# A four-layer conditional residual kernel: the order of work ahead of its attention loop is rewritten

## Chip, core and metric

The kernel runs on one core of a Trainium2 chip, as one program written by hand for the five engines (TensorE, VectorE, ScalarE, GpSimd, SyncE), each with its own instruction stream, joined by semaphores. The metric is the device time in microseconds (us) of one execution; the median of three runs is given.

## What is computed

All numbers are fp32. There are 32 sequences of 32 tokens with 256 channels, and four layers, each added to its input:

```
x = x + einsum('bct,bcd->bdt', x, L0_weights[cond])            # layer 0: tokens of each sequence mixed by a gathered 32x32 matrix
x = x + x @ W1.T + (x @ A[i].T) @ Bm[i].T * scalings[i]        # layer 1: shared weights, a gathered low-rank adapter
x = x + attention(x)                                           # layer 2: below
x = x + x @ W3[e] + b3[e]                                      # layer 3: one gathered expert per sequence
```

Layer 2 projects q (8 heads of 32), k and v (4 heads), normalises and rotates q and k by position, and writes the new k and v rows of each sequence into a paged cache: a table names the block of 16 positions, and a length names where the new tokens start. Where two sequences write the same place, one writer counts. Then each token attends to the last 128 positions of its sequence as the table sees them, new rows included, and the result is projected by Wo.

## The kernel before

**Layout.** A tile is 128 rows, four sequences of 32 tokens; there are 8 tiles. The work has a *front*, which handles all sequences at once, and a *loop* of 43 steps `n`, which is software-pipelined over the 32 sequences: step n takes the scores of sequence n+1 (TensorE, line 1167), masked maximum (VectorE, 948), exponential (ScalarE, 707), and then for earlier sequences normalisation (937), turned probabilities (1183), value products (1200, 1211), the Wo projection (1224), layer 3 (1232, 1237) and the result (983). Keys of four sequences are turned together (1145, 1152).

**The cache.** The cache is far larger than what is read. For every sequence, 11 blocks are fetched; three *units* of 128 blocks cover all. `load_blocks(i)` (GpSimd, 437) gathers 1 MB, keys or values of one unit, by the table entries `tab_i`. `permute(i)` (ScalarE, 582) reorders it into `window[u]`, and `write_window` (SP, 350) writes the unit, 2 MB, as rows of 256 floats (a position's keys and values) into a scratch tensor `kv_rows` in DRAM. The new rows, `kvn`, are written to the same tensor (365). Then GpSimd gathers for each sequence the 128 main rows (`gather_a`, into `kvA` or `blkp`) and for each four sequences 128 tail rows (`gather_b`), by row numbers `rowA` and `rowB`. Sequences 0 to 10 need unit 0, 11 to 22 unit 1, the others unit 2.

**Row numbers.** Which rows of the window are replaced by new ones is found by comparing table entries: `broadcast_blocks` and `count_overwrites` and `find_new_rows` (TensorE, 1020 to 1038) and single VectorE steps between them (870 to 912). The table of 176 candidate rows of each sequence is then shifted by the bits of its start, in four stages of three GpSimd instructions (459 to 468), turned by TensorE (`turn_rows`, 1088) and cast on VectorE (919 to 922). Each VectorE `step` and GpSimd `link` waits for its own result before the next.

**Keys and queries.** `compose` (1040) folds layer 1 into the projection weights, so that k, v and q come from x1, the output of layer 0, and from the adapter's narrow product `xaT`. `project_kv(v, i)` makes keys (v=0) or values (v=1) of four tiles; ScalarE keeps them (`keep_k` with squares, `keep_v`). A `norm_rotate` part on VectorE has five pieces: sums of squares, scaling by the root (the root itself on ScalarE, `root_k`, `root_q`), cosines, sines, and the addition of halves. There are two parts of k with four tiles each and four parts of q with two tiles each; three of the q parts run inside the loop (`Q_PARTS`, at n = 0, 1, 4 to 7 and 8 to 11). `layer1(k)`, four products of 128x512, makes layer 1's own output, all inside the loop, the first behind scores(0).

**Order.** Every engine takes its instructions in the written order, so an instruction that waits holds all that stands behind it. Three orders matter. GpSimd paces its DMAs: a block load waits for the load two before, a main gather for the gather two before:

```
if i >= 2:
    pool.wait_ge(s_bl[i - 2], 16)       # load_blocks
if b >= 2:
    pool.wait_ge(s_kvA[b - 2], 16)      # gather_a
```

Four loads are issued in the front, two (unit 2) behind the first eight main gathers. SP writes window 0, then the new rows (when the rotated keys and the values are there), then window 1; it waits for the first eight main gathers, writes window 2, and then issues the expert weights of layer 3. ScalarE's order in the front is the mix copies, x1 copies, table casts, weights, permutes 0 and 1, the sine table, keys with permute 2, values, permute 3, queries; permutes 4 and 5 stand in the loop at n = 3 and 4 (`LAST_UNIT`).

All inputs but one constant block are loaded by SP, in the order constants, x, Wk, Wv, W1, Wq, adapters, small tables, Wo. The mixing weights of layer 0 are gathered by GpSimd into `kvn` (406), turned on VectorE (827) and copied into `mix`; then TensorE mixes (1009).

## Time and profile before

| | |
|---|---|
| median of 3 runs | 160.25 us (160.22 to 161.3) |
| the profiled execution | 158.52 us, of it 156.7 us from the first to the last instruction (the span) |
| busy in the span | TensorE 128.7 us (82%), VectorE 100.3 (64%), ScalarE 94.7 (60%), GpSimd 81.9 (52%) |
| chain that ended last | TensorE 59%, DMA 12%, VectorE 7%, ScalarE 6%, SP's queue 6%, issue 6% |
| moved by DMA | 32.57 MB, 208 GB/s in the mean |
| granted TensorE clock | 0.967 of full speed in the mean |

PE is TensorE, DVE VectorE, ACT ScalarE, POOL GpSimd, SP SyncE; a name with q (SPq) is the engine's instruction queue as it issues DMAs. Times count from the first instruction. Since all engines share one dependency chain, busy shares say little here; the places where an engine idles and what released it say more.

### The profile page before, as it was taken

The page shows a single profiled execution, that of the slowest core. Times are in us where ns is not written, and L with a number is a line of the kernel's source. Part 1 is how long each engine was busy: PE and PEld are TensorE (multiplying, and loading weights), DVE is VectorE, ACT ScalarE, POOL GpSimd, SP SyncE. Part 2 cuts the span into 40 slices and gives each one's busy share as a digit, 9 for nine tenths or more (in the row PEclk, how much of TensorE's full clock was granted, in tenths as well). Part 3 has the DMA queues.
Part 4 walks back from the last instruction along what each step waited for, and adds up shares of the span by engine and source line. Part 5 has one row for each costly group of instructions (what it writes and reads, how often), then busy time and mean ns, then how long its engine had stood idle before and what let it go on. Part 6 is the DMA issues. An engine that isn't in the chain of part 4 may idle for free.

```text
span 156.7 us, 4257 instructions
## 1 busy us (share of the span) xinstructions
PE 128.7 (82%) x1414; PEld 89.4 (57%) x1414; DVE 100.3 (64%) x376; ACT 94.7 (60%) x288; POOL 81.9 (52%) x121
## 2 busy tenths in 40 slices
PE   0026989999899926997589998799999998999973
PEld 0016875999689812344254573576766565575651
DVE  0758844698527513277567394988888689888421
ACT  3006569775726575268795872777968695766110
POOL 2757126068740667716986076848858665323000
PEclk9999999999999997799956999999999999999999
DMA  4892988960596233691339966787978778365741
GB/s 93 298 276 57 310 282 305 443 293 17 203 453 206 53 108 86 208 407 45 85 107 366 304 203 190 232 248 235 270 217 219 231 203 235 115 190 154 194 138 36
DMA packets 21728, 32.57 MB, mean 208 GB/s; under 512 B 5162, under 2 KB 18730, under 8 KB 20682
## 3 DMA queue, kind: packets, MB, share of 16 engines
q1 hardware_dynamic: 18602, 20.34, 41.1%
q0 software_dynamic: 2960, 11.67, 23.1%
q10 hardware_dynamic: 144, 0.30, 0.6%
q8 instruction: 11, 0.18, 0.4%
q14 instruction: 11, 0.09, 0.2%
HBM read 23.91 MB, written 8.39 MB: 206 GB/s over the span
## 4 chain that ended last, share of the span: by engine, by line
PE 59%; DMA 12%; DVE 7%; issue 6%; ACT 6%; SPq 6%; POOL 1%; DVEq 0%; POOLq 0%
PE bank L1167 5%; PE bank L1060 5%; PE bank L1071 5%; PE bank L1237 5%; PE bank L1084 5%; DMA kvn<-in_L_cond_weights,cond_i 4%; PE bank L1183 4%; PE bank L1224 4%; PE bank L1009 3%; DMA blkp<-kv_rows,rowA 3%; PE bank L1200 3%; PE bank L1232 3%; DMA We<-in_L_cond_W 3%; ACT blkp L591 2%; PE bank L1044 2%
## 5 line engine op out<-in xcount | busy, mean ns | idle before, releaser
L707 ACT ACTIVATE pr<-S,nb 128x160 f32<-128x160 f32 x64 | 27.0, 429 | 6.9 <-DVE nb L948 6.9
L948 DVE CUSTOM_DVE_ANT_0 S<-bank,mask 128x160 f32<-128x160 f32 x64 | 18.0, 317 | 14.4 <-PE bank L1167 13.5
L937 DVE TENSOR_SCALAR pr<-pr,ri 128x128 f32<-128x128 f32 x64 | 25.8, 448 | 1.1
L495 POOL DMA_INDIRECT kvA<-kv_rows,rowA x16 | 15.8, 988 | 15.0 <-DMA kvA<-kv_rows,rowA 10.0
L495 POOL DMA_INDIRECT blkp<-kv_rows,rowA x16 | 16.2, 1014 | 12.7 <-DMA blkp<-kv_rows,rowA 5.8
L1167 PE MATMUL bank<-KT,QT 32*64 32x160 f32 x256 | 18.3, 330 | 2.6 <-DVE nb L948 1.6
L526 POOL TENSOR_TENSOR prB<-pr,ri 128x64 f32<-128x64 f32 x32 | 10.3, 323 | 13.7 <-DVE ri L933 13.4
L694 ACT COPY PTA<-bank 128x256 f32<-128x256 f32 x32 | 11.8, 368 | 5.2 <-PE bank L1183 5.1
L1183 PE MATMUL bank<-cst,pr 128*128 128x128 f32 x64 | 13.3, 290 | 0.2
L1167 PEld LDWEIGHTS bank<-KT,QT 32*64 32x64 f32 x256 | 7.8, 134 | 9.8 <-issue 5.3
L707 ACT ACTIVATION_READ_ACCUMULATOR pr<-S,nb 128x1 f32 x64 | 12.5, 195 | 0.0
L1060 PE MATMUL bank<-x1T,W1T 128*128 128x512 f32 x16 | 10.6, 801 | 0.0
L545 ACT ACTIVATE nat<-cst,hi 128x160 f32<-128x160 f32 x24 | 10.4, 433 | 0.0
L997 PE MATMUL bank<-cst,nat 128*128 128x128 f32 x12 | 2.3, 324 | 9.8 <-DMA nat<-in_L_cond_Wv 9.8
L1183 PEld LDWEIGHTS bank<-cst,pr 128*128 128x128 f32 x64 | 7.4, 143 | 4.6 <-issue 4.1
L1071 PE MATMUL bank<-WkvT,x1T 128*128 128x128 f32 x64 | 9.9, 277 | 0.0
L1224 PE MATMUL bank<-oT,WoT 128*128 128x128 f32 x64 | 9.3, 288 | 0.5 <-DVE oT L966 0.5
L1084 PE MATMUL bank<-WqT,x1T 128*128 128x256 f32 x32 | 8.3, 382 | 0.6 <-ACT BQ L540 0.6
L1071 PEld LDWEIGHTS bank<-WkvT,x1T 128*128 128x128 f32 x64 | 8.5, 192 | 0.5 <-issue 0.5
L1224 PEld LDWEIGHTS bank<-oT,WoT 128*128 128x128 f32 x64 | 7.7, 191 | 1.4 <-DVE oT L966 0.7
L983 DVE TENSOR_TENSOR nat<-bank,be 128x256 f32<-128x256 f32 x8 | 3.4, 421 | 7.0 <-PE bank L1237 7.0
L562 ACT COPY mix<-xaT 32x128 f32<-32x128 f32 x4 | 1.6, 410 | 9.8 <-DVE xaT L827 9.7
(206 smaller groups left out, 302.2 us busy)
## 6 DMA issues: line engine op xcount, KB each, us to landing
We<-in_L_cond_W SPq DMA_DIRECT2D x16, 256.0 KB, 4.4
kvn<-in_L_cond_W SPq DMA_DIRECT2D x16, 256.0 KB, 3.5
kv_rows<-blkp SPq DMA_DIRECT2D x1, 2048.0 KB, 9.2
kv_rows<-blk SPq DMA_DIRECT2D x1, 2048.0 KB, 7.4
kv_rows<-blkp SPq DMA_DIRECT2D x4, 512.0 KB, 5.3
xin<-in_x SPq DMA_DIRECT2D x2, 512.0 KB, 5.1
kv_rows<-kvn SPq DMA_DIRECT2D x2, 512.0 KB, 2.8
be<-in_L_cond_b SPq DMA_DIRECT2D x32, 32.0 KB
```

What stands on the lines that cost most here:

```text
L495: pool.indirect_dma_start(out=kvA(b, slice(0, 2 * KV)), out_offset=None, in_=written(b), in_offset=bass.IndirectOffsetOnAxis(ap=rowA[:, b: ...
L545: act.activation(dist(g)[:, j, :], C("iota", P, 0, KEYS), ACT.Square, bias=hi[:, B4 * g + j:B4 * g + j + 1]) \
L694: act.copy(dst, bank[5 + seq % 2][:, 0:2 * P].rearrange("p (u r) -> p u r", u=2)).then_inc(s_pts, 1)
L707: act.activation(pr[:, n // B4 % 2, u, n % B4, :], S[:, n % 2, u, :], ACT.Exp, bias=nb[:, n % 4, u:u + 1], scale=-1.0, accum_out=rs[:, n % ...
L937: ts(e_, e_, ri[:, n % 8, u:u + 1], None, ALU.mult).then_inc(s_pn, 1)
L948: dve.tensor_tensor_reduce(S[:, n % 2, u, :], bank[2 + (2 * n + u) % 3][:, 0:KEYS], mask[:, n, :], -SCALE, 3e38, ALU.add, ALU.min, nb[:, n ...
L1060: mm(o[:, :], W1T[:, kc, oc * P:(oc + 1) * P], x1T[:, kc, 512 * h:512 * h + 512], start=(kc == 0), stop=False)
L1071: mm(o, x1T[:, kc, tile], WkvT[:, kc, w], start=(kc == 0), stop=False)
L1084: mm(o, x1T[:, kc, t * P:(t + 1) * P], WqT[:, kc, :, :].rearrange("p s c -> p (s c)"), start=(kc == 0), stop=False)
L1167: i_ = mm(bank[2 + i % 3][GS * T * k:GS * T * k + GS * T, 0:KEYS], QT[h, g, j, :], KT[h, g % 2, j, :], start=True, stop=True)
L1183: i_ = tr(bank[5 + seq % 2][:, u * P:(u + 1) * P], src, ident)
L1224: i_ = mm(bank[7][:, oc * P:(oc + 1) * P], WoT[:, s, oc * P:(oc + 1) * P], oT[:, g % 2, :, s, :], start=(s == 0), stop=(s == GS - 1))
```

## The change

It rewrites the order of the front and moves work between engines.

- Loads: W1 is loaded ahead of x; the adapters, the small tables, the expert numbers and Wo are issued by ScalarE instead of SP, behind its constant block.
- `load_blocks` has no pacing, and all six loads are issued one behind the other in the front. The fifth load lands in `QT` instead of `kvn`, and `keep_q(0)`, which overwrites it, waits for permute 4.
- `project_kv(i)` makes keys and values of two tiles together; `keep_kv(t)` copies both and squares the keys.
- The four shift stages of the row numbers run on VectorE, two instructions each, behind the rotation tables of k and ahead of the first k part; the bit steps now stand behind the writers' validity.
- The q parts are two of four tiles; the first runs in the front, the second at n = 1 to 4.
- ScalarE's front holds permutes 2 to 5, eight distances and the squares in a new order; layer1(0) and keep_x2(0) move ahead of turn_ka(0).
- SP writes windows 0 and 1 ahead of the new rows; window 2 still waits for the first eight main gathers.
- `gather_a` has no pacing, and `gather_b(g)` goes ahead of its four main gathers.

The core of the diff:

```diff
@@ sync
             sp.dma_start(cst[:, 0:cols.early], consts[:, 0:cols.early]).then_inc(s_cst0, 16)
+            sp.dma_start(nat[:, :, 0, :], W1.rearrange("(c p) d -> p c d", p=P)).then_inc(s_w1, 16)
...
             write_window(0, 1)
+            write_window(1, 1)
+
             for h in range(2):
                 sp.wait_ge(s_kready, h + 1)
-                sp.wait_ge(s_vk, h + 1)
...
-            write_window(1, 1)
@@ gpsimd
             def load_blocks(i):
                 u, kv = LOADS[i]
-                if i >= 2:
-                    pool.wait_ge(s_bl[i - 2], 16)
...
-            for i in range(4):
+            for i in range(6):
                 load_blocks(i)
...
             def gather_a(b):
-                if b >= 2:
-                    pool.wait_ge(s_kvA[b - 2], 16)
+                if b % B4 == 0:
+                    gather_b(b // B4)
...
-            for i in (4, 5):
-                load_blocks(i)
@@ scalar
+            act.dma_start(natA[:, :], A1.rearrange("n r d -> (n r) d")).then_inc(s_ab, 16)
...
+            act.dma_start(nat[:, :, 3, :], Wo.rearrange("(c p) d -> p c d", p=P)).then_inc(s_wo_l, 16)
...
+            def keep_kv(t):
+                act.wait_ge(s_kvp, t + 1)
+                b_ = bank[1 + t][:, :].rearrange("p (j c) -> p j c", j=2)
+                act.copy(kvn[:, 2 * t:2 * t + 2, :], b_).then_inc(s_kvk, 1)
+                act.activation(ksq[:, 2 * t:2 * t + 2, :], b_[:, :, 0:KV], ACT.Square).then_inc(s_kvk, 1)
...
+            keep_kv(0)
+            keep_kv(1)
+            permute(2)
+            root_k(0)
+            keep_kv(2)
+            permute(3)
+            keep_kv(3)
+            act.wait_ge(s_cst0, 16)
+            distances(0)
+            keep(5, WqT[:, :, :, :].rearrange("p k s c -> p k (s c)"), square(0))
+            keep(5, BQ[:, :], bank[5][:, 0:D])
+            root_k(1)
+            permute(4)
+            keep_qn(0)
+            distances(1)
+            keep_qn(1)
+            root_q(0)
+            permute(5)
+            keep(6, W1T[:, :, :], square(1))
+            keep(7, BT[:, :], bank[2][:, 0:D])
+            keep(8, WoT[:, :, :], bank[3][:, :].rearrange("p (c o) -> p c o", c=2))
+            keep_qn(2)
+            keep_qn(3)
+            root_q(1)
...
+            keep_q(0)
+            keep_q(1)
+            keep_x2(0)
             keep_ka(0)
             keep_kb(0)
@@ vector
+            a, w = 1, WROWS
+            for k in (3, 2, 1, 0):
+                w -= 1 << k
+                step(tt(rows[:, 2, 0:w], rows[:, a, (1 << k):(1 << k) + w], rows[:, a, 0:w], ALU.subtract))
+                step(stt(rows[:, 1 - a, 0:w], rows[:, 2, 0:w], bits[0:B, k:k + 1], rows[:, a, 0:w], ALU.mult, ALU.add))
+                a = 1 - a
+            assert a == 1
+            dve.sem_inc(s_rowf, 1)
...
+                if 1 <= n <= 4:
+                    q_part[1][n]()
@@ tensor
+            pe.wait_ge(s_ab, 48)
             for kc in range(KC):
                 i_ = tr(bank[3][:, kc * P:(kc + 1) * P], natA[:, kc * P:(kc + 1) * P], ident)
             i_.then_inc(s_wt, 1)
+            turn_square(0, nat, 2, [(s_kvw, 32)])
             turn_square(2, nat, 1, [(s_qw, 16)])
+            mix_down(0)
+            mix_down(1)
...
             broadcast_blocks()
             down(0)
-            count_overwrites()
             down(1)
             pe.wait_ge(s_wtA, 6)
-            project_kv(0, 0)
+            project_kv(0)
+            count_overwrites()
             find_new_rows()
...
+            project_kv(1)
+            project_kv(2)
+            turn_rows()
+            project_kv(3)
...
+            turn_q(0)
+            turn_q(1)
+            layer1(0)
             turn_ka(0)
             turn_kb(0)
             scores(0)
-            layer1(0)
```

VectorE's new order from the broadcast on is: writers and hits, both `scale_down`, validity, bit steps, norm scales, `rotations(1)`, row steps, k part 0, row casts, k part 1, `rotations(0)`, q part 0, `masks(0)`, the sums of q part 1, `masks(1)`, and the loop.

## Rows read from the trace of the kernel before

**Rows 1.** Timeline of TensorE, score products 0, 8, 16, 20: start us, us, what, count.

```profile
60.45 0.50 PE L1167 MATMUL bank<-KT,QT 32*64 32x160 f32 x8 [0.40 <-issue]
...
87.59 0.50 PE L1167 MATMUL bank<-KT,QT 32*64 32x160 f32 x8
...
108.53 0.50 PE L1167 MATMUL bank<-KT,QT 32*64 32x160 f32 x8
...
117.41 0.50 PE L1167 MATMUL bank<-KT,QT 32*64 32x160 f32 x8
```

**Rows 2.** Timeline of TensorE, front and first layer-1 products; brackets: idle before, releaser.

```profile
13.30 5.43 PE L1009 MATMUL bank<-mix,xin 128*128 128x128 f32 x32 [2.38 <-DVE mix L833]
...
20.09 1.97 PE L1044 MATMUL bank<-WkvT,nat 128*128 128x256 f32 x8 [0.70 <-issue]
...
27.19 0.61 PE L1071 MATMUL bank<-WkvT,x1T 128*128 128x128 f32 x4
...
29.96 1.59 PE L1037 MATMUL bank<-wr,hit 96*32 96x16 f32 x22
...
44.73 1.03 PE L1084 MATMUL bank<-WqT,x1T 128*128 128x256 f32 x4
...
46.02 1.03 PE L1084 MATMUL bank<-WqT,x1T 128*128 128x256 f32 x4
...
60.88 3.63 PE L1060 MATMUL bank<-x1T,W1T 128*128 128x512 f32 x4
...
66.80 1.98 PE L1060 MATMUL bank<-x1T,W1T 128*128 128x512 f32 x4
```

**Rows 3.** Windows: stretch, length, busy us of each engine, granted clock, DMA.

```profile
56.00:60.00 4.00, 0.29 (x1) 0.14 (x1) 0.69 (x1) 2.88 (x6) 2.59 (x4) 1.00 0.27 91
62.00:64.00 2.00, 2.00 (x3) 0.75 (x3) 1.25 (x2) 0.64 (x4) 1.54 (x2) 0.50 0.25 70
```

**Rows 4.** Timeline of ScalarE: first mix copies, permute 4.

```profile
12.37 1.71 ACT L562 COPY mix<-xaT 32x128 f32<-32x128 f32 x4 [9.72 <-DVE xaT L827]
...
75.94 1.90 ACT L591 COPY blkp<-kvn 128x2048 f32<-128x2048 f32 x1
```

**Rows 5.** Chain that ended last: start us, us, what.

```profile
3.52 6.61 DMA kvn<-in_L_cond_weights,cond_i
...
57.69 1.28 ACT L666
...
92.27 3.97 DMA We<-in_L_cond_W
```

**Rows 6.** Timeline of SP, the longest of its early issues.

```profile
8.20 3.12 SPq L343 DMA_DIRECT2D adp_i<-in_itok_B  x1
```

**Rows 7.** Timeline of VectorE: first bit step, last norm scale, k's last addition, a scaling.

```profile
19.57 0.18 DVE L870 TENSOR_TENSOR sel<-slot,cst 32x32 f32<-32x32 f32 x1
...
21.59 0.18 DVE L887 TENSOR_SCALAR ns<-ns 128x32 f32<-128x32 f32 x1
...
40.83 0.41 DVE L812 TENSOR_TENSOR kvn<-ksq,ksn 128x256 f32<-128x256 f32 x1
...
48.69 0.69 DVE L799 TENSOR_TENSOR blk<-blk,rstd 128x512 f32<-128x512 f32 x1
```

**Rows 8.** Timeline of GpSimd: loads 2 and 3, last row step, first gather.

```profile
21.55 0.93 POOL L442 DMA_INDIRECT blk<-in_L_cond_k_blocks,tab_i  x1 [5.37 <-DMA blk<-in_L_cond_k_blocks,tab_i]
...
24.38 0.94 POOL L442 DMA_INDIRECT kvA<-in_L_cond_v_blocks,tab_i  x1 [1.90 <-DMA blk<-in_L_cond_v_blocks,tab_i]
...
41.80 0.52 POOL L465 TENSOR_TENSOR rows<-rows 32x161 f32<-32x161 f32 x1
...
44.93 1.06 POOL L495 DMA_INDIRECT kvA<-kv_rows,rowA  x1 [2.61 <-DMA kv_rows<-kvn]
```

**Rows 9.** Groups of GpSimd by form: busy us, mean ns, idle before, releaser.

```profile
L483 POOL DMA_INDIRECT kvB<-kv_rows,rowB x4 | 3.8, 944 | 1.2 <-issue 1.2
```

**Rows 10.** DMA issues: queue, count, median us from issue to landing.

```profile
kvA<-kv_rows,rowA POOLq DMA_INDIRECT x16, 2.8
```

More of the change, by code:

```diff
@@ L562, in _ @@
                     act.copy(dst, src).then_inc(s_mixA, 1)
[L563 to L570 removed]
+            keep(1, AT[:, :, :], bank[3][:, 0:D].rearrange("p (c o) -> p c o", c=KC))
+            keep(2, WkvT[:, :, :], square(0))
             act.wait_ge(s_wt, 3)
@@ L773, in _ @@
             dve.sem_inc(s_tidx, 1)
+            dve.wait_ge(s_w1, 16)
+            dve.wait_ge(s_cst, 16)
+            for oc in range(KC):
+                w_ = nat[:, oc, 0, oc * P:(oc + 1) * P]
+                tt(w_, w_, ident, ALU.add).then_inc(s_w1i, 1)
             def masks(g):
@@ L833, in _ @@
                     cp(*mix_part(h, q)).then_inc(s_mix, 1)
-            dve.wait_ge(s_w1, 16)
-            for oc in range(KC):
-                w_ = nat[:, oc, 0, oc * P:(oc + 1) * P]
-                tt(w_, w_, ident, ALU.add).then_inc(s_w1i, 1)
-            dve.wait_ge(s_adp, 32)
+            dve.wait_ge(s_adp, 16)
+            dve.wait_ge(s_scal, 16)
             step(cp(amask[:, :], adp_i[:, :]))
@@ L1132, in _, with turn_q @@
             i_.then_inc(s_wt, 1)
+            project_q(2)
+            project_q(3)
+            def turn_q(i):
+                pe.wait_ge(s_qready, i // 2 + 1)
+                for j in range(2):
+                    for c in range(GS):
+                        i_ = tr(bank[Q_BANK[i]][:, j * D + c * P:j * D + c * P + P],
+                                qn[:, 2 * i + j, c * KV:(c + 1) * KV], ident)
+                i_.then_inc(s_qtr, 1)
             def turn_ka(g):
```

254 lines of the change are left out of this document (86 added, 168 removed).

## Prediction

> **What bounds the kernel now.** I read the chain that ended last, then the starts of the score products on TensorE, and only then engine by engine. The score products divide the run in three [rows 1]. The *front* lasts until scores(0) at 60.45 us. From scores(0) to scores(8) goes 27.14 us, from scores(8) to scores(16) 20.94 us; then eight sequences take 2 × 8.88 us = 17.76 (scores(16) to scores(20) is 8.88), and from scores(16) to the end of the span, 156.7, are 48.2 us. So the *early loop* is slow: its 48.1 us hold sixteen sequences that cost about 35.5 at the later pace. Its known extras are four layer-1 products (1.98 us for four matmuls and, by proportion, a little under 1.0 for two more, 2.9 each; the first took 3.63 instead of 1.98 [rows 2], at a granted clock of 0.50, the 1.2 GHz level, after TensorE had done 0.29 us of work in 4 us [rows 3]), ScalarE's two permutes of 1.90 us each [rows 4], and a wait of 3.97 us for expert weights, which SP could issue only behind the third window [rows 5]. In the front the chain runs through the gather of the mixing weights, then almost wholly through TensorE.
>
> **The front, part by part.** All times after the change are estimates from the rows; I lay the new order of each engine on them.
>
> *Start.* ScalarE idles for 9.72 us ahead of 12.37 [rows 4], and its ten new or old DMA issues go there with the first table load (another table load took 1.28 [rows 5]). On SP one of these issues took 3.12 us [rows 6]; most others are far shorter. If one is that long, all end by about 11 and cost nothing; if three are, ScalarE starts some 2.5 us late. I take nothing, since SP's ring was loaded with the big loads and ScalarE's is not. A gain is excluded: ScalarE has nothing earlier to do. The two identity additions of W1, moved ahead on VectorE, fill its wait for the weights gather.
>
> *Composition.* TensorE's mixing ends at 13.30 + 5.43 = 18.73. Before, the composition began at 20.09; six transposes stood between, and a 0.70 wait [rows 2]. These transposes now come ahead of the mixing, in TensorE's idle time, so composition starts at 18.7: 1.36 us gained. Before, projections began at 27.19; now the second "down" product ends near 25.9. A tile of 256 columns takes 46.02 − 44.73 = 1.29 [rows 2], so one project_kv of two tiles takes 2.6; eight tiles cost what sixteen half tiles cost, and nothing is gained by the regrouping itself. The first project_kv ends at 28.6; count_overwrites now stands behind it instead of between the downs. VectorE then has the valid rows at about 29.3.
>
> *Row numbers.* VectorE now works off its bit steps only behind that point. They took from 19.57 to 21.77, 2.2 us [rows 7], which was hidden ahead of the broadcast and is now on the path; the rotation tables of k take 0.9 more. TensorE's row search, 1.59 [rows 2], is covered by these. Then ten row steps of up to 176 elements (512 elements take 0.69, 256 take 0.41 [rows 7], so about 0.32, and 0.03 from step to step; 0.3 and 0.4 are the bounds, I take 0.35): 29.3 + 2.2 + 0.9 + 3.5 = 35.9. On GpSimd the rows were ready at 42.32 [rows 8]: 6.4 us gained, of which little survives, because the new keys are later (next).
>
> *Keys.* The first k half starts behind the rows: sums 0.7, root 0.3, rotation 3.4 (three instructions of 512 elements, two of 256, a short reciprocal, the gaps), ready at 40.2. The row casts follow until 41.2, then the second half's sums; its root waits on ScalarE behind project_kv(3)'s keeps, four distances (1.4) and the two copies of the composed q weights, until about 43. Queued behind that wait on VectorE is all of q. Second half ready at 46.4. Before it was ready at 41.24 [rows 7]: 5.2 us later. Before, the first gather followed 3.7 us later, at 44.93 [rows 8]. Window 1's 2 MB now stand ahead of the new rows in SP's queue, from about 39.8, and should have drained by 46.4; I keep the 3.1 to 3.7 us, so gathers start at 49.5 to 50.1. With the tail gather first, one per 0.944 + 0.3 = 1.25 [rows 9], the fourth main gather is issued by 55.7 and lands 2.8 later [rows 10], at 58.5.
>
> *Queries.* The q weights are kept at 42.7, project_q(0) and (1) end at 47.9, before 48.8. ScalarE does permute 4 (1.90), keeps, distances(1), keeps: 48.9. Sums of 1024 elements are about 1.23 (0.69 + 2 × 0.27): root at 50.5, rotation of four tiles about 5.5, ready at 56.0. Permute 5 sits on ScalarE beside this. Then one mask group 0.5, sums 1.23, root, exponential table 1.28 + 0.2 [rows 5]: 59.5. ScalarE still owes four q copies, keep_x2(0) and the K copies, while TensorE does layer1(0) and the turns (56.9 to 60.4; its gathers landed at 58.5, so 2 us of room). **scores(0) at 62.4, 1.9 us later than before.**
>
> *Loads.* GpSimd was released by the first load at 21.55 and by the second at 24.38 [rows 8], so one after the other they land 2.83 apart: 21.5, 24.4, 27.2, 30.0, 32.9, 35.7, the later ones perhaps 3 us later because window 0 is written beside them. ScalarE needs them at 22.6, 24.4, 34.3, 37.7, 43.0 and 50.5, and the window that permute 4 awaits is written by about 38: room of 5 us or more from the third on. Unpaced gathers cost GpSimd nothing: before, it was held in their place.
>
> **The loop.** scores(0) to scores(8): TensorE has eight score products (0.45, 3.6), three layer-1 products (2.9, 8.6), turns of keys (1.8), of probabilities and value products (1.9): 15.9. Waits for K copies that stand on ScalarE behind keep_x2 add about 1.3: 17.2. VectorE's second q half, four pieces of 1.3 to 1.6 at n = 1 to 4 beside 1.2 of its own work, lies under the layer-1 products at n = 1 and 3. So scores(8) at 79.6, before 87.59. The permutes are gone from here; SP writes window 2 once the first eight main gathers have landed, at about 64.6, and the experts follow, done long before layer3(0). scores(8) to scores(16) then goes at the later pace, 17.8 instead of 20.94. The remaining 48.2 I leave as they are.
>
> Sum: 62.4 + 17.2 + 17.8 + 48.2 = 145.6. TensorE idles 1.7 us before layer1(0), and again before scores(0); the low stretch shown followed 4 us of near idling [rows 3]. I count one, by 3.63 − 1.98 = 1.65, with nothing and two as bounds: span 147.3. The medians of the runs stand 160.25 − 156.7 = 3.55 above the span (the profiled execution itself took 158.52): **151 us**. This case's own range is 147 to 154.
>
> **The rivals.**
>
> A. *The third queue delays the mixing weights.* Their gather took 6.61 us [rows 5], and the front hangs on it. The small loads now run from ScalarE at that same time; if the gather gets a third of the turns instead of half, some 4.6 of its 6.6 us become 6.9. The new order also wants Wq and both adapter loads before the mixing starts. Plus 2.3: 153.3. For it: TensorE stood waiting for the mix. Against: the same bytes were in flight then, on one queue. The Trainium skill (DMA: Bandwidth & Descriptors, "Queues, rings and completion order") says that each DMA engine takes turns among the queues that have work; by it the delay would be near the full 2.3, where an estimate by bytes alone gives none. No run so far shows three queues at work together.
>
> B. *The rows become the bound.* The new rows are queued behind window 1 and land only after 53, or the gathers are slower than 1.25 apart; then the first keys land at 62.5 and scores(0) is at 66: 155.
>
> C. *No low clock and shorter hand-overs*, 146 to 148.
>
> D. *Slower than before: the six loads share instead of following each other.* Then all land together, near 35.7, the time of the sixth. ScalarE's permute 0 stands in order ahead of the sine table, the square roots and all k and q copies, so everything behind 22.6 moves by 13: 164. It turns slower than before when the second load lands 9 us late, at 33.5. Against it: the first two loads did not land together. For it: never more than two were in flight.
>
> E. *The change doesn't speed the loop.* If the early loop was slow because of VectorE and the clock, and not the permutes and experts, only one layer-1 product leaves it: 62.4 + 24.3 + 20.9 + 48.2 + 3.55 = 159.4. For it: VectorE still has q pieces there. Against: the permutes alone are 3.8 us there [rows 4], and the chain names the weights [rows 5].
>
> **Chances.** Forecast 0.52, A 0.12, B 0.13, C 0.08, E 0.06, D 0.09. A measurement here tells 1% from no change. Faster by over 1% are the forecast, A, C and nearly all of B: 0.83; within 1%, E and the end of B: 0.07; slower by over 1%, D and what adds up with it: 0.10. Range for 8 in 10: 146 (C) to 158 (B with A and a second low stretch), leaving out E, D and the ends.
>
> **What would show it.** Right: rows ready at 35 to 37 on VectorE; scores(0) between 60 and 64; no wait of ScalarE for a load; no expert wait in the chain; scores(8) near 80 and scores(16) near 98. Wrong: ScalarE idle ahead of permute 0 or 1 (D); the first mix copies after 13 (A); TensorE waiting for the main gathers ahead of scores(0) (B); scores(0) to scores(16) still over 42 us (E). What would most likely make the sum wrong is the row of VectorE and ScalarE steps between 29 and 62 us, where some thirty hand-overs are each taken at 0.05 to 0.1 us.

## The result, and the profile after

The median is 147.53 us over 10 executions (145.47 to 149.32), against 160.15 us (158.43 to 162.15) of the kernel before on the same chip: a ratio of 0.9168, 95% interval 0.9117 to 0.9219. The profiled execution took 147.12 us, its span 145.3, its mean granted clock 0.988. In some executions of most kernels the time is over 1.5% above that kernel's shortest, so ratios leave these out (medians keep them, and stand alone where too few others are left), and two of the profiled executions below, third unit late and version 2, are such, so that what is read from them counts only where another kernel shows it too.

The timeline of TensorE, score products 0, 8, 16 and 20, answers to [rows 1] (start us, us, engine, line, operation, count, idle before).

```profile
62.85 0.76 PE L1164 MATMUL bank<-KT,QT 32*64 32x160 f32 x12 [0.40 <-issue]
...
80.57 0.50 PE L1164 MATMUL bank<-KT,QT 32*64 32x160 f32 x8
...
97.62 0.50 PE L1164 MATMUL bank<-KT,QT 32*64 32x160 f32 x8
...
106.25 0.50 PE L1164 MATMUL bank<-KT,QT 32*64 32x160 f32 x8
```

The front is 2.4 us longer; layer1(0), which it now holds, is 0.8 us of that (score product 0 comes at 62.02 with layer1(0) behind it, below), and the rest goes with keys and queries that are ready later. From scores(0) to scores(8) the loop takes 17.72 us instead of 27.14, from scores(8) to scores(16) 17.05 instead of 20.94, from there to the end 47.7 instead of 48.2. So the early loop gave all of the gain, 13.3 us of a span that is 11.4 shorter.

TensorE's front, same view, answers to [rows 2].

```profile
13.30 4.93 PE L994 MATMUL bank<-mix,xin 128*128 128x128 f32 x32
18.07 1.89 PE L1029 MATMUL bank<-WkvT,nat 128*128 128x256 f32 x8
...
24.90 1.03 PE L1055 MATMUL bank<-WkvT,x1T 128*128 128x256 f32 x4
...
28.22 1.59 PE L1022 MATMUL bank<-wr,hit 96*32 96x16 f32 x22 [0.47 <-DVE wr L855]
...
55.59 1.09 PE L1126 MATMUL bank<-cst,blk 128*128 128x128 f32 x8 [2.14 <-DVEq L797]
56.52 3.38 PE L1045 MATMUL bank<-x1T,W1T 128*128 128x512 f32 x4
59.69 1.26 PE L1046 MATMUL bank<-xaT,BT 128*128 128x512 f32 x2
...
64.79 1.98 PE L1045 MATMUL bank<-x1T,W1T 128*128 128x512 f32 x4
```

The mixing still starts at 13.30, the composition follows it at 18.07 without the transposes, and everything down to the queries runs about 1 us ahead of the forecast. TensorE then stands 2.14 us for the rotated queries, turns them, and runs layer1(0) at half clock (granted clock 0.50, the 1.2 GHz level), 3.38 us where the next one takes 1.98. The windows show the clock (length, busy us of TensorE, its weight loads, VectorE, ScalarE, GpSimd, granted clock, DMA share, GB/s). They answer to [rows 3]; this is the only such stretch from 40 us on, and it lies ahead of the loop, where the kernel before had one from 60 to 66 and another from 78 to 86 us.

```profile
54.00:56.00 2.00, 0.41 (x4) 0.41 (x5) 1.82 (x4) 0.97 (x2) 1.68 (x2) 1.00 0.40 104
56.00:58.00 2.00, 2.00 (x10) 1.06 (x9) 1.86 (x3) 0.70 (x2) 1.39 (x3) 0.69 0.30 92
58.00:60.00 2.00, 2.00 (x4) 0.97 (x3) 0.00 (x0) 1.99 (x6) 1.70 (x2) 0.50 0.44 127
```

ScalarE answers to [rows 4]: its first mix copies came 0.46 us earlier, and the permutes have left the loop; none waits for a load.

```profile
11.91 1.71 ACT L549 COPY mix<-xaT 32x128 f32<-32x128 f32 x4 [2.01 <-DVE xaT L808]
...
21.61 3.73 ACT L578 COPY blkp<-blk 128x2048 f32<-128x2048 f32 x2
...
41.77 1.90 ACT L578 COPY blkp<-QT 128x2048 f32<-128x2048 f32 x1
...
49.89 1.88 ACT L578 COPY blkp<-We 128x2048 f32<-128x2048 f32 x1
```

VectorE answers to [rows 7]: the mixing weights in hand, first bit step, last row step, last addition of k.

```profile
9.68 0.18 DVE L807 TENSOR_SCALAR kvn<-kvn 32x32 f32<-32x32 f32 x1 [0.52 <-DMA kvn<-in_L_cond_weights,cond_i]
...
28.09 0.17 DVE L856 TENSOR_TENSOR sel<-slot,cst 32x32 f32<-32x32 f32 x1
...
34.62 0.38 DVE L894 SCALAR_TENSOR_TENSOR rows<-rows,bits 32x161 f32<-32x161 f32 x1
...
44.72 0.42 DVE L794 TENSOR_TENSOR kvn<-ksq,ksn 128x256 f32<-128x256 f32 x1
```

GpSimd answers to [rows 8]: the first gather starts 4.2 us later than before, and the gathers go one behind the other.

```profile
49.12 1.06 POOL L463 DMA_INDIRECT kvB<-kv_rows,rowB  x1 [26.02 <-DMA kv_rows<-kvn]
50.49 1.97 POOL L475 DMA_INDIRECT kvA<-kv_rows,rowA  x1 [0.30 <-issue]
52.76 0.95 POOL L475 DMA_INDIRECT kvA<-kv_rows,rowA  x1 [0.30 <-issue]
```

### The profile page after: what moved, and what is told of

It is laid out like the page before. It is cut to its first block, busy times and chain, and to the rows that moved or that the text cites. A ratio compares the mean times of both kernels' runs of the same rounds, so it can differ in the third digit from the quotient of the medians.

```text
span 145.3 us, 4133 instructions
## 1 busy us (share of the span) xinstructions
PE 123.5 (85%) x1366; PEld 85.6 (59%) x1366; DVE 96.0 (66%) x370; ACT 93.4 (64%) x288; POOL 75.2 (52%) x109
## 4 chain that ended last, share of the span: by engine, by line
PE 63%; SPq 11%; DVE 8%; DMA 7%; ACT 5%; issue 4%; DVEq 0%
PE bank L1164 7%; PE bank L1045 6%; PE bank L1055 5%; PE bank L1180 5%; DMA nat<-in_L_cond_Wv 5%; PE bank L1221 4%; PE bank L1197 4%; PE bank L1234 4%; SPq L376 3%; PE bank L994 3%; DMA kvn<-in_L_cond_W 3%; PE bank L1068 3%; PE bank L1046 3%; SPq L373 2%; PE bank L1002 2%
## 5 line engine op out<-in xcount | busy, mean ns | idle before, releaser
L924 DVE TENSOR_SCALAR pr<-pr,ri 128x128 f32<-128x128 f32 x64 | 21.4, 377 | 1.1
L475 POOL DMA_INDIRECT kvA<-kv_rows,rowA x16 | 18.4, 1149 | 4.3 <-issue 4.3
L463 POOL DMA_INDIRECT kvB<-kv_rows,rowB x4 | 4.3, 1086 | 26.8 <-DMA kv_rows<-kvn 26.0
L502 POOL TENSOR_TENSOR prB<-pr,ri 128x64 f32<-128x64 f32 x32 | 9.5, 297 | 16.4 <-DVE ri L920 16.2
L1164 PE MATMUL bank<-KT,QT 32*64 32x160 f32 x256 | 16.3, 319 | 1.8 <-ACT KT L662 1.0
L1164 PEld LDWEIGHTS bank<-KT,QT 32*64 32x64 f32 x256 | 7.1, 130 | 7.4 <-issue 4.8
L531 ACT ACTIVATE nat<-cst,hi 128x160 f32<-128x160 f32 x24 | 10.4, 434 | 0.0
L1045 PE MATMUL bank<-x1T,W1T 128*128 128x512 f32 x16 | 9.3, 714 | 0.0
L1080 PE MATMUL bank<-cst,natA 128*128 128x128 f32 x2 | 0.7, 434 | 10.1 <-DMA natB<-in_L_cond_Bm 10.1
L1055 PE MATMUL bank<-WkvT,x1T 128*128 128x256 f32 x32 | 8.4, 386 | 0.0
L1068 PEld LDWEIGHTS bank<-WqT,x1T 128*128 128x128 f32 x32 | 5.9, 190 | 2.1 <-ACT BQ L526 1.4
## 6 DMA issues: line engine op xcount, KB each, us to landing
kv_rows<-blkp SPq DMA_DIRECT2D x1, 2048.0 KB, 12.9
```

Of the source, the lines that this page charges most:

```text
L475: pool.indirect_dma_start(out=kvA(b, slice(0, 2 * KV)), out_offset=None, in_=written(b), in_offset=bass.IndirectOffsetOnAxis(ap=rowA[:, b: ...
L531: act.activation(dist(g)[:, j, :], C("iota", P, 0, KEYS), ACT.Square, bias=hi[:, B4 * g + j:B4 * g + j + 1]) \
L924: ts(e_, e_, ri[:, n % 8, u:u + 1], None, ALU.mult).then_inc(s_pn, 1)
L1045: mm(o[:, :], W1T[:, kc, oc * P:(oc + 1) * P], x1T[:, kc, 512 * h:512 * h + 512], start=(kc == 0), stop=False)
L1055: mm(o, x1T[:, kc, t * P:(t + 1) * P], WkvT[:, kc, :], start=(kc == 0), stop=False)
L1068: mm(o, x1T[:, kc, t * P:(t + 1) * P], WqT[:, kc, :, :].rearrange("p s c -> p (s c)"), start=(kc == 0), stop=False)
```

## The experiments

The four lengths of every kernel, read from TensorE's timeline as above, tell where an edit acts. us; "Half clock" names the stretches, in windows of two us from 40 us to the last score product, in which the granted clock was below 1.00 and came down to 0.50.

| kernel | median | score 0 at | 0 to 8 | 8 to 16 | 16 to end | half clock |
|---|---|---|---|---|---|---|
| before | 160.15 | 60.45 | 27.14 | 20.94 | 48.2 | 60 to 66, 78 to 86 |
| changed | 147.53 | 62.85 | 17.72 | 17.05 | 47.7 | 56 to 62 |
| third unit late | 155.96 | 62.78 | 24.95 | 20.15 | 46.8 | 64 to 70, 78 to 86 |
| gathers paced | 156.93 | 62.74 | 24.31 | 17.29 | 51.2 | 64 to 70, 78 to 86, 118 to 124 |
| layer1(0) late | 151.27 | 62.02 | 22.99 | 16.96 | 47.2 | 56 to 68 |
| rows on GpSimd | 147.59 | 62.67 | 19.42 | 16.95 | 47.3 | 64 to 70 |
| small loads on SP | 148.58 | 63.74 | 17.73 | 17.05 | 47.2 | 56 to 62 |
| loads paced | 147.84 | 63.63 | 17.73 | 17.04 | 47.2 | 56 to 62 |
| before + third unit | 153.17 | 60.16 | 22.65 | 19.65 | 47.0 | 60 to 66 |
| before + no gather pacing | 159.06 | 60.52 | 27.19 | 20.26 | 48.0 | 60 to 66, 78 to 86 |
| before + both | 152.74 | 60.42 | 22.56 | 19.29 | 48.1 | 60 to 66 |
| version 1 | 147.93 | 62.49 | 19.32 | 16.95 | 47.2 | 62 to 68 |
| version 2 | 147.60 | 62.00 | 22.81 | 16.95 | 47.0 | 76 to 84 |
| version 3 | 147.46 | 59.84 | 19.56 | 17.40 | 47.1 | none |

### The third unit, taken out of the change and put alone into the kernel before

```diff
 # the changed kernel: third unit late again
-  flat(QT[:, :, :, :].rearrange("p n b c -> p n (b c)")), flat(We_own[...
+  flat(kvn[:, :, :]), flat(We_own[...
-  for i in range(6):
+  for i in range(4):
       load_blocks(i)
...
   for b in range(FIRST):
       gather_a(b)
+  for i in (4, 5):
+      load_blocks(i)
...
-  permute(4)
...
-  permute(5)
...
+  if n in (3, 4):
+      permute(n + 1)
```

> The changed kernel, with the third unit alone put back to its old place: loads 4 and 5 behind the first eight main gathers, permutes 4 and 5 in the loop at n = 3 and 4. Theory (the early loop was slow because of the third unit: two permutes of 1.9 us on ScalarE, and SP's expert weights behind the third window): 4 to 7 us longer than the changed kernel, span 149 to 152, ratio to the kernel before 0.94 to 0.96; scores(0) still at 61 to 63 us, scores(16) at 102 to 104 instead of 97.6, and a wait for expert weights in the chain again. Rival (the early loop was slow because of VectorE's q pieces and the layer-1 product): at most 1.5 us longer, span below 147.

Measured 155.96 us (153.49 to 156.71), 0.9698 of the kernel before (0.9365 to 1.0032; that one's median in this set was 162.19). The interval reaches 1, so the ratio alone doesn't tell this kernel from the one before. Against the changed kernel it is 8.4 us longer by the medians, more than the 4 to 7 expected. The front is the same, 62.78 us; the loss lies in the two stretches that the prediction had named, 7.2 us and 3.1 us in the profiled execution. That execution's span is 154.7 us and the shortest one's 151.4, so the two sizes together are too large by up to 3 us.

```diff
 # the kernel before: third unit early
-  flat(kvn[:, :, :]), flat(We_own[...
+  flat(QT[:, :, :, :].rearrange("p n b c -> p n (b c)")), flat(We_own[...
-  if i >= 2:
-      pool.wait_ge(s_bl[i - 2], 16)
...
-  for i in range(4):
+  for i in range(6):
       load_blocks(i)
...
+  permute(4)                             # behind keep(5, BQ); keep_q(0) waits for it
...
+  permute(5)                             # behind keep(7, BT)
...
-  if n in LAST_UNIT:
-      permute(4 + LAST_UNIT.index(n))
```

> The kernel before, with the third unit alone moved forward: six loads one behind the other, permutes 4 and 5 in ScalarE's front, the fifth load into the tile of the turned queries. Theory (third unit): 5 to 7 us shorter than the kernel before, ratio 0.955 to 0.97, with scores(0) within 0.7 us of its old 60.45. Rival (q pieces and layer 1): within 1.5 us of the kernel before, ratio above 0.99. If the two parts of the gain add up, this ratio and that of the opposite kernel should fill the whole step between 1 and 0.917.

Measured 153.17 us (151.29 to 154.89), against the same 162.19 a quotient of 0.944 without an interval. The surer number is that of the profiled executions: a span of 149.5 us against 156.7, 7.2 of the 11.4 us that the whole change takes off. So the third unit carries most of the change from this side, and 151.4 − 145.3 = 6.1 us or more of it from the other. Why is seen in a kernel that still has it late, the one before without gather pacing (below). Its waits of TensorE, behind score product 0 (engine, line, waited for, us in total, times, longest):

```profile
PE bank L1198 <- ACT PTA L692: 2.6, 2, 2.0
PE bank L1235 <- DMA We<-in_L_cond_W: 1.8, 1, 1.8
```

The 2.6 us are probabilities that stand on ScalarE behind the two permutes, the 1.8 the expert weights behind the window. In the kernel before itself the first wait is the same and the second is shorter:

```profile
PE bank L1200 <- ACT PTA L694: 2.6, 2, 2.0
PE bank L1237 <- DMA We<-in_L_cond_W: 0.6, 1, 0.6
```

Behind the stands for the probabilities the clock falls: 78 to 86 us runs low in each of the three kernels that permute in the loop. The prediction had the permutes and the weights, but not this third part.

### The pacing of the gathers, put back and taken out alone

```diff
 # the changed kernel: a gather waits for the one two before
+  if b >= 2: pool.wait_ge(s_kvA[b - 2], 16)
```

> The changed kernel with one part undone: a main gather waits again for the landing of the gather two before it. Theory (GpSimd's own 1.2 to 2 us for one gather sets the pace, and a gather lands 2.8 us after its issue): the wait holds a gather by at most 0.5 us, the score products from 2 on move by less than 0.5, the time is 147 to 148.3 us. Rival (the unpaced gathers are part of the gain, because the early loop consumes keys as they come): score product 8 comes 1.5 to 3 us later than 80.6, time 149 to 150.5 us.

Measured 156.93 us (155.79 to 158.57; the kernel before 160.58): 9.4 us lost, far over both expectations. GpSimd's timeline of that kernel, around the window's write:

```profile
67.29 1.91 POOL L477 DMA_INDIRECT kvA<-kv_rows,rowA  x1 [0.30 <-issue]
69.50 0.95 POOL L477 DMA_INDIRECT kvA<-kv_rows,rowA  x1 [0.30 <-issue]
73.64 1.42 POOL L477 DMA_INDIRECT kvA<-kv_rows,rowA  x1 [3.19 <-DMA kvA<-kv_rows,rowA]
```

The same place in its chain that ended last (start us, us, what):

```profile
67.29 6.09 DMA kvA<-kv_rows,rowA
73.64 1.42 POOL kvA L477
75.55 3.83 DMA kvA<-kv_rows,rowA
```

TensorE's timeline behind it:

```profile
77.86 0.33 PE L1144 MATMUL bank<-cst,kvA 128*128 128x128 f32 x1 [0.48 <-DMA kvA<-kv_rows,rowA]
79.43 0.47 PE L1144 MATMUL bank<-cst,kvA 128*128 128x128 f32 x1 [1.24 <-DMA kvA<-kv_rows,rowA]
79.69 0.64 PE L1182 MATMUL bank<-cst,pr 128*128 128x128 f32 x2
80.25 0.44 PE L1199 MATMUL bank<-PTA,kvA 128*32 128x64 f32 x8
80.63 0.81 PE L1166 MATMUL bank<-KT,QT 32*64 32x160 f32 x8
81.37 3.78 PE L1047 MATMUL bank<-x1T,W1T 128*128 128x512 f32 x4
```

One gather is issued at 67.29, 0.6 us behind the window's write (66.68 on SP, 2 MB), and lands 6.1 us later instead of 2.8 [rows 10]. The pace makes GpSimd stand 3.19 us for it, so the eleventh and twelfth gather go late, TensorE stands 1.7 us, and runs at half clock behind that. The same happens near 119 us. TensorE's waits for gathers are 2.4 us in all. Of the 6.6 us more from score 0 to 8, 1.7 are layer1(1) at half clock in place of layer1(0), as with the rows on GpSimd (19.42); the rest are these 1.7 us and the low clock behind them.

The late landing is not the pace's doing: in the changed kernel the two gathers issued at 65.35 and 67.39, beside the same write, land 5.9 and 6.1 us after their issue too. But there the next one goes without waiting for them, and TensorE waits for none. This step, from late landing to late issue, is what the pace adds.

```diff
 # the kernel before: the same wait taken out
-  if b >= 2: pool.wait_ge(s_kvA[b - 2], 16)
```

> The kernel before with one part of the change alone: its main gathers no longer wait for the landing of the gather two before. Theory (the wait decides only where keys come late and the loop is fast: before, the first gather goes at 44.9 instead of 49.1, and the loop stands for permutes and expert weights): the time stays within 1.5 us of the kernel before, 158.5 to 162 us. Rival (the wait costs the same wherever it stands, as the 9 us that it cost in the changed kernel): 150 to 154 us. Rival on the other side (more gathers in flight beside the third window's write and the expert weights delay these): 162 us or more.

Measured 159.06 us, ratio 0.9989 (0.9925 to 1.0053): nothing. The profile had 15.8 us of GpSimd waiting for its own gathers before (10.0 and 5.8), and none now; the engine waits for VectorE's reciprocals instead, 27.6 us against 13.4.

```diff
 # the kernel before with the third unit early (above), and
-  if b >= 2: pool.wait_ge(s_kvA[b - 2], 16)
```

> The kernel before with two parts of the change: the third unit written early (with the six loads that it needs) and the gathers not paced. The third unit alone gave 153.2 us and a span of 149.5, with 13 us of GpSimd waiting for its own gathers but none of TensorE. Theory (there the wait cost nothing yet, since the gathers started 4.4 us earlier): 151.5 to 153.5 us, span 148 to 150. Rival (the two together are the whole change): 147 to 148.5 us, span 145 to 146.5, score products 8 to 16 in 17.1 us instead of 19.7.

Measured 152.74 us (152.25 to 153.5), 0.9614 (0.9512 to 0.9716), within the theory's time, its span of 150.4 a little above. So the wait is free in the old front, with the third unit late or early, and costs 9 us in the new one. What differs, as far as the traces show, is the room that the gathers have: the new front issues the first main gather at 50.49 instead of 44.93 [rows 8]. With the third unit early in the kernel before, the pace makes GpSimd stand 2.27 us beside the window's write too, but the twelfth gather goes at 70.63 and lands 3.8 us later, 2.7 us before TensorE turns that group of keys at 77.09. In the paced new order it goes at 75.55, and TensorE is there first. No run moves the gathers alone.

### layer1(0) behind the first score product

```diff
-  layer1(0)                              # ahead of turn_ka(0)
   turn_ka(0); turn_kb(0); scores(0)
+  layer1(0)
```

> The changed kernel, with the first layer-1 product and its copy back behind scores(0). Theory (ahead of the keys it lies where TensorE would wait for the main gathers): scores(0) about 1 us earlier, then 2.9 to 4.5 us of product between scores(0) and scores(2), so in sum 2 to 3.5 us longer, ratio 0.93 to 0.94. Rival (TensorE's work is the same wherever it stands): within 0.7 us, ratio 0.912 to 0.922.

Measured 151.27 us (150.46 to 151.29), 0.9471 (0.9371 to 0.957). Score product 0 comes only 0.8 us earlier, since the keys behind the exponential table bound it, and the stretch to 8 is 5.3 us longer. Its timeline of TensorE:

```profile
61.14 0.47 PE L1150 MATMUL bank<-cst,kvB 128*128 128x128 f32 x1 [2.15 <-ACT KT L655]
62.02 0.81 PE L1165 MATMUL bank<-KT,QT 32*64 32x160 f32 x8 [0.40 <-issue]
62.76 3.78 PE L1046 MATMUL bank<-x1T,W1T 128*128 128x512 f32 x4
66.33 1.63 PE L1047 MATMUL bank<-xaT,BT 128*128 128x512 f32 x2
```

ScalarE's copy keep_x2(0) moved with it. The product runs at half clock in either place; ahead of the keys, 3.6 of its 4.4 us (56.52 to 60.95) lie in time in which TensorE waits anyway.

### The row steps back on GpSimd

```diff
-  step(tt(rows[:, 2, 0:w], ...)); step(stt(rows[:, 1 - a, 0:w], ...))     # VectorE, four stages
+  link(ptt(...)); link(pool.tensor_scalar(...)); link(ptt(...))           # GpSimd, four stages
```

> The changed kernel, with the eight shift steps of the row numbers back on GpSimd as twelve instructions; rows turned behind the composition of q and cast behind the second k half, as before. Theory (the gathers wait for the new keys and not for the row numbers, and the front's end is set by q): within 1 us of the changed kernel, ratio 0.91 to 0.925; the first k half is ready 1 to 2 us earlier, the second at the same time, and the first gather still starts at 48 to 50. Rival (the move to VectorE is what brings the front down): 3 us or more longer, ratio 0.935 or more, first gather after 52.

Measured 147.59 us (147.08 to 148.1), 0.9247 (0.9151 to 0.9342): no difference that can be told. The rows end at 41.7 instead of 35.0, yet the first gather goes at 49.60 instead of 49.12, in an execution whose front was already 1.1 us late at the validity of the rows (28.91 against 27.79). Keys, not rows, bound the gathers, so these 6.7 us were worth nothing that can be seen.

### The small loads on SP's queue

```diff
-  act.dma_start(natA, ...) ... act.dma_start(nat[:, :, 3, :], Wo)   # nine loads
+  sp.dma_start(natA, ...) ... sp.dma_start(nat[:, :, 3, :], Wo)     # behind Wq
```

> The changed kernel with one part undone: the ten small loads go from SyncE's queue again, behind Wq, as in the kernel before. In the changed order TensorE turns the adapter matrices ahead of the mixing, so their late arrival now stands ahead of the mixing. Theory (the queue of a load matters because its consumer was moved): the mixing starts 1.5 to 3 us later than at 13.30, score product 0 at 64.3 to 66, and the time is 149 to 150.5 us. Rival (the third queue shares bandwidth with the gather of the mixing weights, so taking it away pays): the weights land before 9.2 instead of 9.7 and the time is 146.5 or below. Rival (queues do not matter, the loads are off the path): 147 to 148 us, score product 0 at 62.8.

Measured 148.58 us (147.58 to 149.32; before 160.58). TensorE's timeline:

```profile
12.72 0.66 PE L1080 MATMUL bank<-cst,natA 128*128 128x128 f32 x2 [12.72 <-DMA natB<-in_L_cond_Bm]
13.17 1.91 PE L982 MATMUL bank<-cst,nat 128*128 128x128 f32 x8
14.88 4.25 PE L994 MATMUL bank<-mix,xin 128*128 128x128 f32 x32
```

The adapters arrive 2.7 us later, the mixing starts 1.6 later, and 0.9 of it reaches score product 0: the mixing itself waits less (4.25 us instead of 4.93). By the medians the kernel is about 1 us longer, below the theory's range, and its executions overlap with those of the changed kernel. The cause isn't separated either: the mixing weights were late in this execution as well, VectorE took them at 10.74 instead of 9.68 and had the mix copies 1.25 us later (13.10 instead of 11.85), which alone could hold the mixing for most of the 1.6. VectorE begins to turn them at 11.17 here, at 9.8 to 10.5 in eight kernels with three queues, at 11.56 in version 2, which has three queues too, and at 10.2 to 10.4 in the four kernels with the old loads. So no delay by the third queue shows.

### The block loads paced

```diff
+  if i >= 2: pool.wait_ge(s_bl[i - 2], 16)
```

> The changed kernel with one part undone: a block load waits again for the load two before it, so that at most two are in flight. Theory (loads follow each other by themselves, and ScalarE has 5 us of room from the third on): the last load lands 0 to 2 us later, and the time is 147 to 148.2 us. Rival (the paced loads end so late that permute 5 and the copies of q behind it are late): ScalarE is idle ahead of a permute, score product 0 at 64 to 66, time 149 to 151 us. Other rival (six loads at once slow the windows of new rows, 12.9 instead of 9.2 us for window 0, and pacing helps): the first gather goes before 48.5 instead of 49.1 and the time is 146.7 or below.

Measured 147.84 us (146.89 to 149.84; before 160.58), score product 0 at 63.63 of which 0.4 us stands already at the composition (18.47), and the loop the same to 0.01 us. Neutral, as the theory had it; no permute waits for a load. That score product 0 moves by 0.8 us here with the same time also says how little the 0.9 of the small loads shows.

### Three versions to beat the change

Version 1:

```diff
+  layer1(0)                              # TensorE; waits for six of eight q copies
   turn_q(0)
   turn_q(1)
-  layer1(0)
...
+  keep_q(0)                              # ScalarE
+  keep_q(1)
   root_q(1)
   act.activation(warm[:, 1:2], eps[:, 0:1], ACT.Exp)
-  keep_q(0)
-  keep_q(1)
...
-  masks(0)                               # VectorE
   q_part[1][SUMS]()
+  masks(0)
```

> A version meant to beat the changed kernel: layer1(0) goes on TensorE ahead of the turn of q, in the 2.1 us in which TensorE waits for q; the two first copies of q on ScalarE go ahead of the second root, and the second sums of q on VectorE ahead of the first masks. Theory (score product 0 waits for a chain through q, root, table load, copies on ScalarE, and layer1(0) fits into a wait): score product 0 at 60.8 to 62.0 instead of 62.85, layer1(0) partly at the full clock, time 145.3 to 146.7 us. Rival (layer1(0) costs the same at half clock wherever it stands, and the score product waits for the keys and not for q): 147 to 148 us. Rival on the other side (layer1(0) runs past the arrival of q and delays it): score product 0 after 63.3, time above 148.5 us.

147.93 us (147.53 to 150.19; before 160.58). layer1(0) now runs at full clock in TensorE's gap, but the gain is only 0.36 us: the first copy of keys stands on ScalarE behind the root, the table and the layer-1 copy, TensorE stands 2.92 us for it, and the half clock comes behind that, on layer1(1) (64.74, 3.27 us). The stretch moved and was not saved, and the time is the rival's, 147 to 148 us.

Version 2 is version 1 and, on ScalarE:

```diff
-  root_q(1)
-  act.activation(warm[:, 1:2], eps[:, 0:1], ACT.Exp)
-  keep_x2(0)
   keep_ka(0)
   keep_kb(0)
+  root_q(1)
+  act.activation(warm[:, 1:2], eps[:, 0:1], ACT.Exp)
+  keep_x2(0)
```

> The version before it (layer1(0) ahead of the turn of q) with one more move: on ScalarE the copies of the first keys stand ahead of the second root of q, the exponential table and the copy of layer 1. In that version TensorE stood 2.9 us for the first copy of keys, which was 61.1 on ScalarE behind these three. Theory (ScalarE's order bounds score product 0, and TensorE's 2.9 us of standing brings the half clock of 64 to 68): score product 0 at 60.2 to 61.2, a shorter half-clock stretch or none, span 142 to 144.8, time 143.7 to 146.5 us. Rival (the table load moves behind the copies and now holds the first exponentials, so that the gain is given back): score product 0 at 60.2 to 61.2, but score product 8 still at 80.5 to 82, time 147 to 148.5 us.

147.60 us (145.89 to 150.95; ratio 0.9223, 0.9109 to 0.9336). In its profiled execution the mixing began 1.8 us late (15.11), so its score product 0 at 62.00 answers to about 60.2 by estimate, as the theory had it; but TensorE stood 1.85 us for two gathers issued beside the window's write and fell to half clock behind them. That profile alone proves nothing; the paced kernel above shows the same meeting. In two of its five executions, of 145.89 and 147.60 us, the mean granted clock was 1.000, so the stretch doesn't always come. The time misses the theory's range and is the rival's, though nothing shows the rival's cause.

Version 3 is version 2 and, on SP:

```diff
-  for b in range(FIRST):
-      sp.wait_ge(s_kvA[b], 16)
-  write_window(2, 4)
...
+  sp.wait_ge(s_perm[5], 1)
+  for b in range(B4):
+      sp.wait_ge(s_kvA[b], 16)
   for b in range(NE):
       expert(b)
+  for b in range(B4, FIRST + 3):
+      sp.wait_ge(s_kvA[b], 16)
+  write_window(2, 4)
```

> The second version (keys copied ahead of the table load) with one more move: SyncE issues the first eight expert weights (2 MB) as soon as the first four main gathers have landed, and writes the third window only when eleven have landed, instead of window first, behind eight gathers, and experts after it. In the second version two gathers issued beside the window's write landed over 5 us late; TensorE stood 1.85 us for them and then ran at half clock from 76 to 83. Theory (those two transfers in a row are the next bound, and what the earlier score product 0 gains is given back there): no wait of TensorE for kvA, the half-clock stretch of 76 to 84 gone, score product 8 less than 17.9 us behind score product 0, span 141.5 to 144, time 143.3 to 146 us. Rival (the gathers now share with the experts instead, and land as late): a wait for kvA remains, time 146.5 to 148.5 us. Rival on the other side (the third window comes too late for gather 16 and GpSimd, in order, holds the small products behind it): GpSimd waits for the window near 80, time 149 us or more.

147.46 us (145.26 to 149.83; ratio 0.9238, 0.9111 to 0.9364). Its TensorE:

```profile
59.84 0.76 PE L1166 MATMUL bank<-KT,QT 32*64 32x160 f32 x12 [0.40 <-issue]
...
61.78 1.98 PE L1047 MATMUL bank<-x1T,W1T 128*128 128x512 f32 x4
...
65.10 0.33 PE L1144 MATMUL bank<-cst,kvA 128*128 128x128 f32 x1 [0.26 <-DMA kvA<-kv_rows,rowA]
65.93 0.33 PE L1144 MATMUL bank<-cst,kvA 128*128 128x128 f32 x1 [0.50 <-DMA kvA<-kv_rows,rowA]
```

Score product 0 comes 3.0 us earlier than in the changed kernel and the clock never falls, in the only profiled execution of which this holds; its span is 143.9 us. The mean granted clock was 1.000 in three of the six executions and 0.977 to 0.988 in the others. Of the 3.0, 1.8 are given back by score product 8, of them 0.76 in a wait for the gathers of the second group, which now share with the experts. The theory wanted no such wait and less than 17.9 us to score product 8; both missed, and the median is the rival's. The trace shows about 1.4 us less; the intervals of the two kernels overlap, so it isn't shown to be faster.

## Why the prediction was right, and where it missed

The forecast, 151 us with a range of 146 to 158, was 3.5 us too long: the time lies at the lower edge of the 147 to 154 that the case itself was given, and inside rival C's 146 to 148. Its terms against the trace:

| term | forecast | measured |
|---|---|---|
| front, with one half-clock stretch | 62.4 + 1.65 = 64.05 | 62.85 |
| scores(0) to scores(8) | 17.2 | 17.72 |
| scores(8) to scores(16) | 17.8 | 17.05 |
| scores(16) to the end | 48.2 | 47.7 |
| outside the span, by the medians | 3.55 | 147.53 − 145.3 = 2.2 |

*Front.* Step by step it came as laid out, a little earlier: composition 18.07 (18.7 forecast), rows 35.0 (35.9), first keys 39.4 (40.2), second 45.1 (46.4), first gather 49.12 (49.5), q 55.5 (56.0). The start is what was mis-sized: the mixing took 4.93 us instead of 5.43, and the first projection began at 24.90. Part of that is chance, since the same mixing took 4.25 to 5.60 us in the runs above. The long early issue of [rows 6] was laid to SP's loaded ring, but the same load took 2.69 us to issue on ScalarE, so the length belongs to this load; one such issue was allowed for, and it cost nothing. Of the rows the prediction said that little of 6.4 us survives; the experiment shows none.

*Half clock.* One stretch was counted at 1.65, and one came, in the forecast place: (3.38 − 1.98) + (1.26 − 1.02) = 1.64 us, the last figure being the same small product at full clock. That it met the count so closely is partly luck, for not all of the stretch reached score product 0. In three kernels with layer1(0) in the same place (third unit late, gathers paced, rows on GpSimd) it ran at full clock behind the same stand; in the paced one:

```profile
56.37 1.09 PE L1128 MATMUL bank<-cst,blk 128*128 128x128 f32 x8 [2.13 <-DVEq L799]
57.30 1.88 PE L1047 MATMUL bank<-x1T,W1T 128*128 128x512 f32 x4
```

From that turn of the queries to score product 0 these three take 6.37 us, the changed kernel 7.26. So 0.9 of the 1.64 us reached the front's end; the rest fell into TensorE's wait for ScalarE's copy of the keys. In the three the clock then fell for layer1(1) and cost 1.7 us there.

*Early loop.* The reason stood: permutes and expert weights leave it (third unit early in the kernel before: 27.14 and 20.94 us become 22.65 and 19.65), and a layer-1 product leaves it too (5.3 us back when it returns). What the prediction hadn't seen is the half clock of 78 to 86 behind the permutes in the kernel before. And its 3.97 us for the expert weights [rows 5] are the transfer as a piece of the chain: TensorE waited 0.6 us for them. These losses do not add up: 8.4, 9.4 and 3.7 us for the third unit, the pacing and layer1(0) are more than the 12.6 gained, so each move is worth this much only with the others in place. The stretch from 8 to 16 also fell below the later pace of before, 17.05 instead of 2 × 8.88; with the third unit early alone it is 19.65, and there VectorE still has q pieces between the maxima, for which one score product waits 1.24 us near 95 us. The new q parts were not tried alone. The pace behind score product 16 went to 8.63 and then 8.16 per four sequences; why was not tried.

*Unpaced gathers.* Here a step failed. "Unpaced gathers cost GpSimd nothing" is true, but the prediction gave them no worth either, while the pacing in the new order costs 9.4 us. The sum held because the change took the wait out in the same move; with it left in, the same sum would have been about 6 us too low, 151 against 156.93. The condition for a late gather was in rival B, which priced the first keys alone and not the gathers beside the third window's write.

*Outside the span.* 3.55 mixed two things. The profiled execution of before took 158.52 − 156.7 = 1.82 us beyond its span, and that of after 147.12 − 145.3 = 1.82 too. The other 1.73 was that the profiled execution was shorter than the median; after it was 0.4. That is 1.3 of the 3.5 us.

*Rivals.* A is refuted: the mixing weights were in hand at 9.68 us, the first mix copies at 11.91, before the 13 that it named, and taking the third queue away brought them no sooner. By the rule of the Trainium skill (DMA: Bandwidth & Descriptors, "Queues, rings and completion order") each DMA engine takes turns among the queues with work. The traces don't bear out that this costs the gather anything here, 9.68 us with three queues and 10.74 with two. B didn't come: TensorE has no wait for a gather. It is near, though, as the paced kernel and version 3 show. C has the number but came only by its second half: the clock did fall once, and the hand-overs were shorter. D is refuted by the permutes at 21.61 without a wait; the loads landed one behind the other, at 19.6, 23.4, 25.9, 28.8, 33.5 and 38.9 us. E's price is refuted from both sides by the third unit; of its cause, VectorE's q pieces, up to 2.6 us between score products 8 and 16 remain possible (19.65 with the third unit early, 17.05 with the whole change).

## What to carry to other kernels

A wait that paces a queue has to be weighed again in each new order: the same wait was worth nothing that could be told (0.1%) in the old order, where its engine had slack, and 6% in the new. Count with a stand of TensorE the half clock that may follow it, and ask where the next long product lies; and look for the next late thing before moving work earlier, as versions 1 to 3 each found it one step on. Compare an execution's time with its own span, and keep its distance from the median as a term of its own.

## What the runs showed of the hardware

The half clock can follow short stands: in the paced kernel behind 1.7 us for two gathers (0.48 and 1.24), with a few turns and a score product between, layer1 took 3.78 us instead of 1.98. It need not: version 3 stood 0.76 us for two gathers and the changed kernel 1.01 us for keys at 70.14, and the granted clock stayed at 1.00. It came once about the end of the front in all profiled executions but those of the last two versions, on layer1(0) in some and on layer1(1) in others. It fell on layer1(1) in version 1, where layer1(0) had moved ahead of the stand, but also in three kernels (third unit late, gathers paced, rows on GpSimd) where layer1(0) stood as in the changed kernel; why is open.

Engine work beside GpSimd was slower on both sides. With the row steps on GpSimd, VectorE beside them:

```profile
37.66 0.83 DVE L796 TENSOR_TENSOR ksq<-kvn,rot 128x512 f32<-128x512 f32 x1
38.53 0.77 DVE L799 TENSOR_TENSOR ksn<-kvn,rot 128x512 f32<-128x512 f32 x1
39.33 0.64 DVE L804 TENSOR_TENSOR kvn<-ksq,ksn 128x256 f32<-128x256 f32 x1
39.89 0.67 DVE L805 TENSOR_TENSOR kvn<-ksq,ksn 128x256 f32<-128x256 f32 x1
```

These take 0.69, 0.69, 0.42 and 0.42 us in the changed kernel, and a GpSimd step of 162 columns took 0.86 and 1.02 beside them, where those of 168 columns took 0.53 and 0.71 alone. A main gather issued at 50.49 in the changed kernel, while VectorE multiplied 128x1024 elements, took GpSimd 1.97 us instead of 0.95, though another at 52.76 beside a like product took 0.95. The Trainium skill (SBUF — State Buffer, "SBUF: two separate sides") has VectorE operations with two SBUF inputs and GpSimd operations that read SBUF exclude each other, the later one blocked until the earlier ends. The slower instructions agree with that in direction, the gather of 52.76 doesn't show it.

A gather of 2.8 us lands in 6.1 when it is issued beside the 2 MB write of a window, and window 0's own write took 12.9 us beside the last four of the six block loads (9.2 in the kernel before, with fewer loads beside it), where window 1's took 6.4.
